# Gates of experts spread by transfers through device memory in a two-layer attention and mixture-of-experts kernel

### Which function is being tuned?

```python
# first mixture: 15 experts of width 128, the 3 largest probabilities kept
logits = xt @ router_W + router_b
probs = softmax(logits); top_p, top_i = top_k(probs, 3)
cw = zeros((n, 15)).at[arange(n)[:, None], top_i].set(top_p)
h = relu(einsum('nd,edh->neh', xt, eW1) + eb1)
ye = einsum('neh,ehd->ned', h, eW2) + eb2
out = shared(xt) + einsum('ned,ne->nd', ye, cw)
# second mixture: 64 experts of width 32, 8 kept and made to sum to 1
tw, ti = top_k(softmax(xf @ router_w + router_b), 8); tw = tw / sum(tw)
routed += where(ti == e, tw, 0).sum(-1)[:, None] * (silu(xf @ W1 + B1) @ W2 + B2)   # for each e
```

### Which lines change?

The one-hot tables and their products go. The gates are kept in one full-precision tile, written to device memory (`gw`), and read back spread over all partitions, two experts (or two blocks of four) at a time, into one of four new buffers (`gb`), both issued by SyncE. `eg` takes its gates from that buffer, and the bank of the first product is given back after `ea`. The first products no longer wait for `mf`, the product of the gates with the second biases, which is now one full-precision product for each half of the tokens in place of two reduced ones. The experts of the second mixture are laid out in another order. The weights' pairs get a fifth buffer, two pools that limit score steps (`A`, `B`) shrink from 5 to 4, and the planner's priorities are set anew.

```diff
-         "V0": 2, "V1": 2, "negmax": 4, "rr": 2, "pair": 4, "norm": 16, "front": 1, "hold": 2, "turn": 1, "A": 5, "B": 5}
-MOST = 9
+         "V0": 2, "V1": 2, "negmax": 4, "rr": 2, "pair": 5, "gate": 4, "norm": 16, "front": 1, "hold": 2, "turn": 1, "A": 4, "B": 4}
+MOST = 8
-OFFSETS = [0, 8239, 24478, 40717, 56957, 75196, 88435, 94675]
-BIAS = {"r3": -2000, "vc": 5000, "rstd": -1000, "half": -12000, "pk": -8000, "hi": 5000, "ge": 7000, "tx": 9000, "stack1": 4000,
...
+OFFSETS = [0, 14569, 31138, 51707, 74276, 98845, 123414, 139983]
+BIAS = {"pair": 5000, "w0": 8000, "nm": 8000, "r1": 4000, "stack1": 1000, "tx": 3000, "weights": -8000, "ea": -3000}
-STICK = 2000
+STICK = 1000
...
-        add("ACT", "cshi", (m,), 270, [("ct", (m,))])
-        add("DVE", "cslo", (m,), 448, [("cshi", (m,))], give=[("bank", ("ct", m))])
+        add("ACT", "cshi", (m,), 270, [("ct", (m,))], give=[("bank", ("ct", m))])
+        add("SP", "gw", (m,), 600, [("cshi", (m,))], late=2200)
+        for g in range((NROUTED[m] + 1) // 2):
+            add("SP", "gb", (m, g), 600, [("gw", (m,))], take=[("gate", (m, g))], late=3000)
-            add("POOL", "pair", (m, g), 530, [("ro", (m,))], take=[("pair", (m, g))], late=2800)
-        add("PE", "mf", (m,), 460, [("cslo", (m,))], take=[("bank", ("moe", m))])
+            add("POOL", "pair", (m, g), 530, [("ro", (m,))], take=[("pair", (m, g))], late=3300)
+        add("PE", "mf", (m,), 435, [("cshi", (m,))], take=[("bank", ("moe", m))])
-            add("PE", "eu", (m, e), 432 + 117 * routed, [("pair", (m, e // 2)), ("mf", (m,)), ("tc", (n,))],
+            add("PE", "eu", (m, e), 432, [("pair", (m, e // 2)), ("tc", (n,))],
-            add("ACT", "ea", (m, e), 360, [("eu", (m, e))], give=[] if routed else [("bank", ("eu", m, e))],
+            add("ACT", "ea", (m, e), 360, [("eu", (m, e))], give=[("bank", ("eu", m, e))],
-                add("DVE", "eg", (m, e), 335, [("ea", (m, e))], give=[("bank", ("eu", m, e))])
-            add("PE", "ed", (m, e), 446, [("eg" if routed else "ea", (m, e))] ,
+                add("DVE", "eg", (m, e), 335, [("ea", (m, e)), ("gb", (m, e // 2))], give=[("gate", (m, e // 2))])
+            add("PE", "ed", (m, e), 446, [("eg" if routed else "ea", (m, e))] + ([] if e else [("mf", (m,))]),
...
+            def gw(b, m):
+                for s, v in still(sp, "cshi", b, m):
+                    sp.wait_ge(s, v)
+                sp.dma_start(gates_out[m][:, :], CS[m][0:NEXPERTS[m], :]).then_inc(s_gates_out, 16)
+
+            def gb(b, m, g):
+                for s, v in still(sp, "gw", b, m):
+                    sp.wait_ge(s, v)
+                k = inst("gate", b, m, g)
+                vacated(sp, "gate", b, m, g)
+                if m == 0:
+                    n = min(2, E0 - 2 * g)
+                    src = gates_out[0][2 * g:2 * g + n, :].unsqueeze(0).to_broadcast([P, n, S])
+                    sp.dma_start(gates[k][:, 0:n, :], src).then_inc(s_gates[k], 16)
+                else:
+                    src = gates_out[1][8 * g:8 * g + 8, :].rearrange("(j c) n -> j (c n)", c=2).unsqueeze(1).to_broadcast([4, HR, 2 * S])
+                    sp.dma_start(gates[k][:, :, :].rearrange("p c n -> p (c n)"), src).then_inc(s_gates[k], 16)
...
-                ins = pe.matmul(dst[:, 0:S], expert(b, m, e)[:, 0:C], page(b, "xT", (1, 6)[m])[:, :], start=True, stop=True)
-                if e < NROUTED[m]:
-                    if m == 0:
-                        lhs = pick0[:, e:e + 1].to_broadcast([P, P])
-                    else:
-                        lhs = pick1[:, 4 * e:4 * e + 4, :].rearrange("p e d -> p (e d)")
-                    ins = pe.matmul(dst[:, S:2 * S], lhs, CS[m][:, :], start=True, stop=True)
-                return ins
+                return pe.matmul(dst[:, 0:S], expert(b, m, e)[:, 0:C], page(b, "xT", (1, 6)[m])[:, :], start=True, stop=True)
...
+                for s, v in still(dve, "gb", b, m, e // 2):
+                    dve.wait_ge(s, v)
                 g = page(b, "G", m, e)
-                return dve.tensor_tensor(g[:, :], bank(b, "eu", m, e)[:, S:2 * S], g[:, :], ALU.mult)
+                return dve.tensor_tensor(g[:, :], gates[inst("gate", b, m, e // 2)][:, e % 2, :], g[:, :], ALU.mult)
```

More of the change, by code:

```diff
@@ L64 @@
 POOLS = {"bank": 8, "sums": 1, "moe": 1, "page": 31, "stage": 2, "slot0": 2, "slot1": 5, "probs": 3, "X": 6, "ctx": 6,
-         "V0": 2, "V1": 2, "negmax": 4, "rr": 2, "pair": 4, "norm": 16, "front": 1, "hold": 2, "turn": 1, "A": 5, "B": 5}
-MOST = 9
+         "V0": 2, "V1": 2, "negmax": 4, "rr": 2, "pair": 5, "gate": 4, "norm": 16, "front": 1, "hold": 2, "turn": 1, "A": 4, "B": 4}
+MOST = 8
 BRIEF = ("low", "S", "mhl", "G", "yT", "br", "X1")
-OFFSETS = [0, 8239, 24478, 40717, 56957, 75196, 88435, 94675]
-BIAS = {"r3": -2000, "vc": 5000, "rstd": -1000, "half": -12000, "pk": -8000, "hi": 5000, "ge": 7000, "tx": 9000, "stack1": 4000,
-        "back0": -17000, "w0": 7000, "yt": -3000, "ed": -8000, "mask": 1000, "r1": -1000, "pq": 3000, "nm": 8000, "lns": 8000,
-        "ea": -3000, "lnp": -3000, "dl": -3000, "r2": -8000, "causal": 3000, "pair": -2000, "lo": -1000, "load": -8000,
-        "mt": -3000}
+OFFSETS = [0, 14569, 31138, 51707, 74276, 98845, 123414, 139983]
+BIAS = {"pair": 5000, "w0": 8000, "nm": 8000, "r1": 4000, "stack1": 1000, "tx": 3000, "weights": -8000, "ea": -3000}
 SWITCH = 20000
@@ L90 @@
 BORROWS = 1
-BY_DMA = ("load", "weights", "store", "out0", "back0", "stack1", "rows", "pair")
+BY_DMA = ("load", "weights", "store", "out0", "back0", "stack1", "rows", "pair", "gw", "gb")
 class Step:
@@ L548, in build @@
         mask_qk = sb("mask_qk", [P, P], BF16)
-        pick0 = sb("pick0", [P, E0], F32R)
-        pick1 = sb("pick1", [P, E1, HR], F32R)
         sum_lhs = sb("sum_lhs", [P, NC, HR])
@@ L553, in build @@
         bias_p = col("bp")
-        b2hi = [sb(f"b2hi{m}", [P, C], F32R) for m in (0, 1)]
-        b2lo = [sb(f"b2lo{m}", [P, C], F32R) for m in (0, 1)]
         X = several("X", [P, T, C])
@@ L583, in build @@
         cw = expl
-        CS = [sb(f"CS{m}", [P, S], F32R) for m in (0, 1)]
+        CS = [sb(f"CS{m}", [P, S]) for m in (0, 1)]
+        gates = several("gate", [P, 2, S])
         banks = [ctx.enter_context(nc.psum_tensor(f"bank{k}", [P, 512], F32)) for k in range(POOLS["bank"])]
         hold = [nc.dram_tensor(f"hold{k}", (2, 2 * NC, 4, D0, NC * S), F32).ap() for k in range(POOLS["hold"])]
+        gates_out = [nc.dram_tensor(f"gates{m}", (NEXPERTS[m], S), F32).ap() for m in (0, 1)]
         def sem(name):
@@ L598, in build @@
         s_ones, s_pads = sem("ones_ready"), sem("pad_rows")
-        s_b2hi = [sem(f"high_part_of_b2{m}") for m in (0, 1)]
+        s_gates_out = sem("gates_written")
+        s_gates = [sem(f"gates{k}") for k in range(POOLS["gate"])]
         s_product, s_bias = sem("bias_product"), sem("bias_row")
@@ L668, in at @@
                 return s_rows1[PLAN.inst["slot1", quad]], 32 * uses(quad)
+            if name == "gw":
+                return s_gates_out, 16 * PLAN.place["gw", key]
+            if name == "gb":
+                return s_gates[PLAN.inst["gate", key]], 16 * PLAN.nth["gate", key]
             if name == "pair":
@@ L823, in store @@
                 sp.dma_start(dram_o[b], x_of(b)[:, :, :]).then_inc(s_stored[inst("X", b)], 16)
-            play("SP", dict(load=load, weights=weights, out0=out0, back0=back0, stack1=stack1, rows=rows, store=store))
+            play("SP", dict(load=load, weights=weights, out0=out0, back0=back0, stack1=stack1, rows=rows, gw=gw, gb=gb, store=store))
             for b in range(NB):
@@ L854, in fill_later @@
                 for m in (0, 1):
-                    pool.memset(CS[m][:, :].bitcast(F32), 0.0)
-                wide = lambda at: ident[:, at:at + E1].unsqueeze(2).to_broadcast([P, E1, HR])
-                pool.tensor_tensor(pick1[:, :, :], wide(0), wide(E1), ALU.add)
+                    pool.memset(CS[m][:, :], 0.0)
                 pool.drain()
@@ L1256, in mf @@
             def mf(b, m):
-                for s, v in still(pe, "cslo", b, m):
-                    pe.wait_ge(s, v)
                 for s, v in still(pe, "cshi", b, m):
                     pe.wait_ge(s, v)
+                if first(pe, f"weights{m + 1}"):
+                    pe.wait_ge(s_w[m + 1], 16 * (m + 1))
                 dst = begin(b, "moe", m)
                 for t in range(T):
-                    for x, part in enumerate((b2hi[m], b2lo[m])):
-                        ins = pe.matmul(dst[:, t * C:(t + 1) * C], CS[m][:, t * P:(t + 1) * P], part[:, :], start=t == 0 and x == 0,
-                                        stop=False, skip_group_check=True)
+                    ins = pe.matmul(dst[:, t * C:(t + 1) * C], CS[m][:, t * P:(t + 1) * P], col(("eb2", "fb2")[m]), start=t == 0,
+                                    stop=False, skip_group_check=True)
                 return ins
@@ L1275, in eu @@
                     pe.wait_ge(s, v)
```

(29 more changed lines are left out.)

### What does the profiler show before the change?

How to read it: one execution, slowest core, us unless ns; L and a number is a source line. 1 busy time by engine, 2 the same in 40 slices (tenths; PEclk the granted TensorE clock), 3 DMA queues, 4 the chain that set the end, 5 groups by cost and what they waited for, 6 DMA issues and landing times.

```text
span 1129.5 us, 24370 instructions
## 1 busy us (share of the span) xinstructions
PE 1012.7 (90%) x9564; PEld 791.3 (70%) x9564; DVE 718.9 (64%) x1968; ACT 667.6 (59%) x1448; POOL 340.3 (30%) x566
## 2 busy tenths in 40 slices
PE   5668969998989899999999869889999999999988
PEld 4346657577668667779876747756887778877877
DVE  6665765867837885766754945495656656565442
ACT  4445545575575556764776378347666658566543
POOL 6122322323422512442422116133242343202221
PEclk9686969999999899999999989999999999999998
DMA  6423173164164525264246503624362360742332
GB/s 245 140 94 122 43 180 106 42 183 107 46 171 133 125 55 122 59 155 122 62 111 178 172 12 88 198 67 105 85 166 63 91 159 26 186 91 77 99 96 63
DMA packets 46739, 125.53 MB, mean 111 GB/s; under 512 B 12704, under 2 KB 17824, under 8 KB 46368
## 3 DMA queue, kind: packets, MB, share of 16 engines
q1 hardware_dynamic: 34336, 85.69, 28.8%
q0 software_dynamic: 11520, 37.76, 11.7%
q10 hardware_dynamic: 768, 0.53, 0.2%
HBM read 59.44 MB, written 13.11 MB: 64 GB/s over the span
## 4 chain that ended last, share of the span: by engine, by line
PE 49%; DVE 20%; DMA 11%; ACT 9%; SPq 6%; issue 2%; ACTq 1%; POOL 1%; POOLq 0%; DVEq 0%
PE bank L1292 9%; PE bank L1279 9%; DVE t_negmax L1668 8%; ACT t_probs L1473 5%; DMA t_pair<-in_pieces 5%; SPq L807 4%; PE bank L1164 3%; PE bank L1343 3%; DVE t_negmax L1667 3%; PE bank L1127 3%; PE bank L1215 2%; PE bank L1190 2%; PE bank L1285 2%; DMA t_slot1q<-t_page 2%; PE bank L1386 2%
## 5 line engine op out<-in xcount | busy, mean ns | idle before, releaser
L1473 ACT ACTIVATE t_probs<-bank 128x512 f32<-128x512 f32 (+1 forms) x512 | 254.7, 591 | 64.5 <-PE bank L1152 40.0
L1668 DVE TENSOR_REDUCE t_negmax<-bank 128x2 f32<-128x512 f32 x384 | 245.3, 684 | 38.9 <-PE bank L1127 27.1
L1523 ACT ACTIVATE t_page<-bank,t_resident 128x256 f32<-128x256 f32 x288 | 131.9, 477 | 144.7 <-PE bank L1285 125.3
L1771 DVE TENSOR_TENSOR t_page<-bank,t_page 128x256 f32<-128x256 f32 x248 | 101.2, 422 | 141.3 <-ACT t_page L1523 136.0
L1279 PE MATMUL bank<-t_page,t_pair 128*128 128x256 f32 x576 | 176.4, 400 | 15.6 <-DMA t_pair<-in_pieces 14.2
L1292 PE MATMUL bank<-t_pair,t_page 128*128 128x128 f32 x1152 | 158.3, 278 | 3.5 <-DVE t_page L1771 3.1
L1292 PEld LDWEIGHTS bank<-t_pair,t_page 128*128 128x128 f32 x1152 | 143.9, 192 | 14.5 <-DVE t_page L1771 5.9
L994 POOL DMA_DIRECT2D t_pair<-in_pieces x144 | 79.7, 556 | 180.1 <-PE bank L1292 179.7
L884 POOL TENSOR_TENSOR t_rstd<-t_ve,t_minus_half 128x2 f32<-128x2 f32 x80 | 56.6, 710 | 231.7 <-DVE t_ve L1599 160.4
L1285 PE MATMUL bank<-t_CS,t_pick 128*128 128x256 f32 x248 | 120.4, 485 | 0.0
L1279 PEld LDWEIGHTS bank<-t_page,t_pair 128*128 128x128 f32 x576 | 92.5, 199 | 27.6 <-DMA t_pair<-in_pieces 18.0
(11 more groups left out here) (160 smaller groups left out, 1693.1 us busy)
## 6 DMA issues: line engine op xcount, KB each, us to landing
t_pair<-in_pieces POOLq DMA_DIRECT2D x144, 256.0 KB, 3.6
t_slot1q<-t_stage_hi SPq DMA_DIRECT2D x128, 128.0 KB, 2.6
t_slot1k<-t_stage_hi SPq DMA_DIRECT2D x128, 128.0 KB, 2.5
t_slot1q<-t_stage_lo SPq DMA_DIRECT2D x64, 128.0 KB, 2.7
t_slot1k<-t_stage_lo SPq DMA_DIRECT2D x64, 128.0 KB, 2.5
hold<-t_stage_hi SPq DMA_DIRECT2D x28, 256.0 KB
t_slot0q<-hold SPq DMA_DIRECT2D x12, 512.0 KB, 4.3
t_slot0k<-hold SPq DMA_DIRECT2D x12, 512.0 KB, 5.1
```

Source lines behind the costliest of these rows:

```text
L1473: return act.activation(probs[inst("probs", b, a, h // 4)][:, h % 4, 0:n], bank(b, "sb", a, h)[:, 0:n], ACT.Exp, scale=scale)
L1523: return act.activation(page(b, "G", m, e)[:, :], bank(b, "eu", m, e)[:, 0:S], f, bias=col(bias, e, 1))
L1668: return dve.tensor_reduce(to[:, 0:T, x], src[:, :].rearrange("p (t n) -> p t n", t=T), AX.X, ALU.max, negate=True)
L1771: return dve.tensor_tensor(g[:, :], bank(b, "eu", m, e)[:, S:2 * S], g[:, :], ALU.mult)
```

### What were the times without the change?

| what | value |
| --- | --- |
| median of 3 runs | 1127.83 us (1127.49 to 1128.85) |
| the profiled execution, its own time | 1131.19 us |
| its span in the profile | 1129.5 us |
| TensorE matmuls / weight loads busy | 1012.7 us (90%) / 791.3 us (70%) |
| VectorE / ScalarE / GpSimd busy | 718.9 (64%) / 667.6 (59%) / 340.3 us (30%) |
| mean granted clock of TensorE | 0.958 of full speed |
| bytes moved by DMA | 125.53 MB, mean 111 GB/s |

### What was predicted before the run?

TensorE was taken to set the pace in the two mixtures of experts. 18 us from its removed products plus 3 us for VectorE, less 6 us for tail and transfers, gives 15 us: 1127.8 to 1113 us, range 1090 to 1133 us.

### What happened to the run time?

Run time went up by 7.3%.

The changed kernel takes 1209.91 us (median of 4 runs, 1207.07 to 1221.36) against 1128.34 us for the kernel before: a ratio of 1.0735, 95% interval 1.066 to 1.081. It is 82 us slower. The profiled execution took 1207.96 us.

The account below looks back on a forecast made before the run.

Parts of the forecast that it names:

- TensorE sets the pace, and somewhat over half of the 30 us of its removed products comes through: In both mixtures of experts: 248 one-hot products of 0.12 us leave TensorE's stream, 30 us, of which 18 us is gained.
- 3 us for VectorE: Gain added for VectorE, where 16 subtractions go and the gating multiply should cost no more: 3 us.
- The multiplication by gates costs no more from SBUF: VectorE's gating multiply, 422 ns out of PSUM, reads SBUF instead and should cost no more.
- 128 reads move 33.5 MB, about 10 points more load on engines 41% busy: DMA engines: 128 added gate reads of 256 KB, priced by the weight queue's 37.76 MB for 11.7% of engine time.
- Write and read put some 7 us between routing and the first gating: Each estimated by the weights' 3.6 us; other work can cover most of the 7 us, except in the last batch.
- take off 6 us for the uncovered tail and slower transfers: Loss of 6 us set against the gains, for the last batch's uncovered write and read and for slower transfers.
- The way to the other side: extra transfers delay those that the chain already waits for, 1138 us: DMA's 124 us of chain grows 20%, 25 us, plus 6 us tail, against 21 us saved; slower given 0.22.

### Why was the prediction wrong?

The main cause of the 82 us is the reads of gates, above all those of the second mixture: their source has 4 rows outermost, and they kept about 4 of the 16 DMA engines busy. With only their layout changed, to an outermost count of 32, so that the same bytes load nearly all 16 (a share of 0.92 in place of 0.26), the kernel took 1149.7 in place of 1209.9 us: 60 us less.

Point by point:

- **TensorE sets the pace, and somewhat over half of the 30 us of its removed products comes through.** Nothing contradicts this, but it was not tested by itself. With the gate transfers and their waits left out, the changed kernel took 1112.9 us against 1128.5 us: 15.6 us gained by all other parts together, among them the new order and the fifth weight buffer. The forecast had 18 us for TensorE and 3 us for VectorE. That the forecast of 1113 us meets this run is in part luck: the forecast had taken off 6 us for transfers, which this run does not have.
- **The multiplication by gates costs no more from SBUF.** Held: 428 ns, 422 ns from PSUM.
- **128 reads move 33.5 MB, about 10 points more load on engines 41% busy.** The reads are 32.5 MB, since the last of each first mixture holds one expert. As a mean, the load was about right: the shares of both large queues went from 40.5% of 1129.5 us to 45.7% of 1206.2 us, which is 94 us of all 16 engines, or 8 points of the old span. But a mean over 16 engines says nothing of a transfer that uses 4. In a stretch with only such reads the DMA share was 0.26, at 102 GB/s, and VectorE waited.
- **Write and read put some 7 us between routing and the first gating.** About right: in the last sequence's second mixture the write was issued at 1170.91 us and the first gating began at 1177.68 us, 6.8 us later. What the sum lacked is that seven more reads follow, 2.6 us apart at best, where two blocks' work takes 1.75 us when the gates are there.
- **"take off 6 us for the uncovered tail and slower transfers".** This is the step that failed. It priced the gate reads by the weights, as a mean load and as the delay of a first read, and left out how fast a stream of them arrives; the transfers cost 97 us. By the runs, 60 us of that is the reads on four engines (75 us with the planner's settings of the kernel before), 29 us goes away when the spread reads are cut to a quarter of their bytes, and about 8 us is left for issues, waits and the remaining bytes (1120.6 against 1112.9 us with no transfers).
- **The way to the other side: extra transfers delay those that the chain already waits for, 1138 us.** The side was right, the cause only in the second place. DMA's part of the chain rose from 11% to 25%, but 12 points of the 25 are the gate reads themselves and 2 the writes, and the weights' part went from 5% to 4%. Landing of weights rose from 3.6 to 5.4 us, yet to 4.5 us without any gate transfer, so about half of that rise belongs to other parts of the change; the new order alone, in the kernel before, left it at 3.5 us, and the fifth buffer was not tried alone. The delay of other transfers shows where the reads are spread: weights are then 8% of the chain, and reading a quarter of the bytes cut TensorE's waits for weights from 26.1 to 14.6 us.

The new order is not the culprit, though its settings (the planner's priorities and pool limits) by themselves slow the kernel before by 29 us: with the old settings the changed kernel took 1245.6 in place of 1209.9 us, and 1170.7 in place of 1149.7 us with spread reads. The lower granted clock (0.915, 0.958 before) goes with TensorE's waiting; it was 0.935 with reads spread and 0.945 with no gate transfers. How much of the loss it carries by itself was not tried.

Open: with reads spread, the change still loses 21 us against the kernel before. It was not tried whether an order planned with the measured landing of those reads (3.9 us, where the plan has 3.0 us), or a way of spreading gates that moves fewer bytes, would keep some of the 15.6 us.

### What carries over to other kernels?

Before a transfer is priced by another of the same size, look at the outermost counts of both of its sides: a stream of 256 KB reads with 4 rows outermost came at 102 GB/s, the same bytes with 32 outermost at 273 GB/s. Price a stream of transfers by its spacing against its consumer's pace, not by the latency of its first one. And a value spread by reading it 128 times is a real load for the DMA engines: even over all engines, 32.5 MB of reads with their writes and waits cost 37 us (1149.7 against 1112.9 us with no transfers), more than the 30 us that the forecast gave the TensorE products they replaced.

### What did the runs show of the hardware?

Four times the engines did not give four times the rate: 102 GB/s on about 4.2 engines is 24 GB/s for each, 273 GB/s at a share of 0.92 (14.7 engines) is 19 GB/s for each. Both read the same few kilobytes over and over. The weights, which are not read over and over within a transfer, moved at 18 GB/s for each busy engine in the kernel before (37.76 MB in 11.7% of 16 engines over 1129.5 us), so a rate of 18 to 19 GB/s is not peculiar to repeated reading; why the rate of one engine falls was not tried. The Trainium skill, "DMA: Bandwidth & Descriptors", section "Rules for kernel authors", advises an outermost count that is a multiple of 16, ideally the 128 partitions; the runs agree, with 1209.9 us at a count of 4 against 1149.7 us at 32.
